# GpSimd waits for the landing of its own gathers at four places of a routed feed-forward stage

**Profile.** One profiled execution on the slowest core, in us unless ns is written; L12 is line 12 of the kernel. 1 busy time (PEld: TensorE's weight loads), 2 busy tenths in 40 slices (PEclk: granted clock), 3 DMA queues, 4 the chain that ended last, 5 costly groups with the idle time before them and its releaser, 6 DMA issues.

```text
span 494.0 us, 11508 instructions
## 1 busy us (share of the span) xinstructions
PE 466.6 (94%) x3407; PEld 401.9 (81%) x3407; DVE 387.3 (78%) x997; ACT 290.9 (59%) x750; POOL 204.7 (41%) x248
## 2 busy tenths in 40 slices
PE   6899999999999999999999999898999887999993
PEld 6689899899999999899899899887987554665552
DVE  5779987987987987987987988768879588556762
ACT  2667666665765765755756757464552455655550
POOL 4327732421521521520520503632620777457773
PEclk9999999999999999999999999998999999999998
DMA  6451310210310210220210096229997345565665
GB/s 189 136 113 50 98 43 5 85 51 0 87 52 0 83 55 0 69 70 0 64 42 0 0 329 225 86 68 296 305 304 224 98 138 155 191 175 162 194 183 168
DMA packets 60662, 56.72 MB, mean 115 GB/s; under 512 B 4896, under 2 KB 57968, under 8 KB 60528
## 3 DMA queue, kind: packets, MB, share of 16 engines
q1 hardware_dynamic: 55984, 45.18, 31.2%
q0 software_dynamic: 3936, 10.55, 7.6%
q10 hardware_dynamic: 704, 0.52, 0.3%
HBM read 45.72 MB, written 16.81 MB: 127 GB/s over the span
## 4 chain that ended last, share of the span: by engine, by line
PE 77%; DVE 9%; POOL 4%; issue 4%; DMA 2%; ACT 2%; DVEq 1%; SPq 0%; POOLq 0%; ACTq 0%
PE bank L997 19%; PE bank L998 18%; PE bank L999 18%; PE bank L1078 6%; PE bank L1399 6%; PE bank L1422 3%; POOL yg L898 2%; PE bank L1003 1%; PE bank L1411 1%; POOL h_row L748 1%; DMA yg<-y_dram,y_slot 1%; DVE gate_of_odd L2121 1%; POOL xs_dram L817 1%; DVE qk_lo L1802 1%; DVE xT L2113 1%
## 5 line engine op out<-in xcount | busy, mean ns | idle before, releaser
L708 POOL TENSOR_TENSOR w_lo<-st_c,w_hi 128x512 fp32r<-128x512 f32 x32 | 41.2, 1288 | 175.1 <-ACT w_hi L1488 175.1
L1525 ACT ACTIVATE prob<-bank,nmax 128x256 f32<-128x256 f32 x128 | 59.6, 471 | 74.1 <-DVE nmax L1810 73.6
L1810 DVE TENSOR_REDUCE nmax<-bank 128x2 f32<-128x512 f32 x64 | 44.0, 688 | 23.9 <-PE bank L999 23.8
L1825 DVE TENSOR_SCALAR prob<-prob,rinv 128x256 f32<-128x256 f32 x128 | 57.5, 490 | 2.3
L1802 DVE SCALAR_TENSOR_TENSOR qk_lo<-bank,b_col,qk_hi 128x512 fp32r<-128x512 f32 x64 | 47.6, 744 | 14.5 <-ACT qk_hi L1517 14.5
L1517 ACT ACTIVATE qk_hi<-bank,b_col 128x512 fp32r<-128x512 f32 x64 | 44.0, 688 | 22.3 <-PE bank L999 20.9
L997 PE MATMUL bank<-hT_hi,w_lo 128*128 128x512 f32 x128 | 51.3, 401 | 1.9 <-DVE qk_lo L1802 1.2
L1399 PE MATMUL bank<-moe_w,xT 128*64 x192 | 46.5, 385 | 5.5 <-DVE gate_of_odd L2121 3.7
L998 PE MATMUL bank<-hT_lo,w_hi 128*128 128x512 f32 x128 | 50.7, 396 | 0.0
L999 PE MATMUL bank<-hT_hi,w_hi 128*128 128x512 f32 x128 | 50.4, 394 | 0.0
L1401 PE MATMUL bank<-gate_of_odd,xT 128*64 128x256 f32 x192 | 46.6, 385 | 0.0
(11 more groups left out here) (288 smaller groups left out, 1505.6 us busy)
## 6 DMA issues: line engine op xcount, KB each, us to landing
y_dram<-ysb SPq DMA_DIRECT2D x24, 256.0 KB, 2.4
moe_w<-in_w_gate SPq DMA_DIRECT2D x8, 512.0 KB, 8.3
moe_w<-in_w_up SPq DMA_DIRECT2D x8, 512.0 KB, 7.8
moe_w<-in_w_down SPq DMA_DIRECT2D x4, 1024.0 KB, 9.1
st_c<-in_wq_codes SPq DMA_DIRECT2D x16, 128.0 KB
st_c<-in_wk_codes SPq DMA_DIRECT2D x16, 128.0 KB
st_c<-in_wv_codes SPq DMA_DIRECT2D x8, 256.0 KB
st_c<-in_wo_codes SPq DMA_DIRECT2D x8, 256.0 KB
```

The lines of the kernel that those rows point to most:

```text
L1525: ex = act.activation(prob[:, i % 4, qt, :], bS[i % 2][:, qt * S:(qt + 1) * S], ACT.Exp, bias=nmax[:, i % 2, qt:qt + 1], scale=-1.0, accum ...
L1810: dve.tensor_reduce(nmax[:, i % 2, :], bS[i % 2][:, :].rearrange("p (q k) -> p q k", q=2), AX.X, ALU.min).then_inc(v_max, 1)
L1825: sc = dve.tensor_scalar(prob[:, j % 4, qt, :], prob[:, j % 4, qt, :], rinv[:, j % 2, qt:qt + 1], None, ALU.mult)
```

**Timings so far.**

| what | before |
|---|---|
| measured, median of 3 | 496.31 us |
| the profiled execution's own time | 495.75 us |
| its span | 494.0 us |
| granted TensorE clock, mean | 0.989 |
| TensorE busy | 466.6 us (94%) |
| VectorE busy | 387.3 us (78%) |
| ScalarE busy | 290.9 us (59%) |
| GpSimd busy | 204.7 us (41%) |
| row gathers, line 870 | 32, mean 1048 ns on GpSimd |
| output gathers, line 898 | 32, mean 994 ns on GpSimd |

**Computes.**

```python
x = x + attention(layernorm(x))                      # 16 heads of 128
x = x + expert_by_token_id(layernorm(x))             # 4 experts
# third part: xs = layernorm(x), 1024 x 256
scores = sigmoid(xs @ router_w.T)                    # 1024 x 32
_, idx = top_k(scores + bias, 4)
w = take_along_axis(scores, idx); w = w / (w.sum(-1) + 1e-20)
out = sum over experts e of  mlp_e(xs) * combine[:, e]
mlp(x) = (silu(x @ wg) * (x @ wu)) @ wd              # 256 -> 128 -> 256
x = x + out + mlp_shared(xs)
```

**Modification.** Four waits are added to GpSimd's program; nothing else differs. Ahead of row gather 4 it waits for gather 3's landing, and ahead of gather 8 for gather 7's. Ahead of the first token gather it waits for the last eight row gathers, and ahead of the fifth for the first four token gathers.

```diff
+ROW_PAUSES = (4, 8)
...
             for n in range(ROWS):
                 wait(pool, t_x, n - STEPS + 1)
+                if n in ROW_PAUSES:
+                    pool.wait_ge(d_g[(n - 1) % STEPS], 16 * ((n - 1) // STEPS + 1))
                 pool.indirect_dma_start(out=xg[:, n % STEPS, :], out_offset=None, in_=h_dram,
                                         in_offset=bass.IndirectOffsetOnAxis(ap=source[:, n:n + 1], axis=0),
                                         bounds_check=T - 1, oob_is_err=False).then_inc(d_g[n % STEPS], 16)
...
             pool.wait_ge(d_x2, 16)
             for t in range(NT):
                 pool.wait_ge(t_gu, SH + 7 + t // 2)
+                if t == 0:
+                    for n in range(ROWS - STEPS, ROWS):
+                        pool.wait_ge(d_g[n % STEPS], 16 * (n // STEPS + 1))
+                if t == HT:
+                    pool.wait_ge(d_xt[0], 16 * HT)
                 pool.indirect_dma_start(out=x_all[:, t, :], out_offset=None, in_=x2_dram,
                                         in_offset=bass.IndirectOffsetOnAxis(ap=dest[:, t:t + 1], axis=0)).then_inc(d_xt[t // HT], 16)
```

**Forecast.** VectorE paces the blocks from about 390 to 418 us, then TensorE, and GpSimd's output gathers the end. Added waits, mostly absorbed, lose 0.5 to 1.5 us, 1 us likely, onto 496.3: 497.3 us, range 494.0 to 501.5.

**Outcome.** Slower: a run takes 1.2% more time than it did.

With the four waits the kernel took 501.27 us (median of 10 runs, 500.53 to 503.00); the kernel before, run beside it, took 495.71 us (10 runs). The ratio is 1.0117, with a 95% interval of 1.0093 to 1.0140: 5.6 us slower. The forecast was 1 us. (The ratios and their intervals are taken over all runs and can differ a little from the quotient of two medians.)

A forecast was written before the change was run, and what follows sets the result against it.

The forecast's parts named there:

- late rows that were to be mostly absorbed: Tiles 4 and 5: tile 5 lands near 393.5 us, block 1 about a microsecond late, mostly absorbed in TensorE's 1.29 us idle.
- a wait put at nothing: Ahead of the token gathers: costs next to nothing, as the store already waited for lands as late as the last row.
- delays set one by one against the same slack: Behind the fourth token gather: about 2.5 us against 3.44 us idle ahead of the output gathers, whose start hardly moves.
- the slot table put at a few tenths: Slot table behind the token gathers: a few tenths of a microsecond can be lost there and at tiles 8 and 9.
- the second pause: Ahead of gather 8: delays gathers about as much as the first; a few tenths can be lost at tiles 8 and 9.
- The idle time of 3.17 us ahead of gather 28: GpSimd idled 3.17 us there for a transpose, slack for the later row gathers running some 3.5 us late.
- The price of one pause: Row gathers: gather 3 lands some 2.8 us after issue, so gather 4 starts 1.7 us late; both pauses some 3.5 us.
- The way to 503 us: Longer TensorE holes around 392 to 397 us cost clock for several blocks; output gathers begin late; slower by over 1%: 0.22.

**Why the prediction was wrong.**

The direction was right and the size was not: 1 us was forecast, 5.6 us were measured (501.27 against 495.71 us). That 501.27 us still lies inside the stated range, up to 501.5, is owed to the width of the range: the terms added up to 1.5 us at most. Four steps failed: late rows that were to be mostly absorbed, a wait put at nothing, delays set one by one against the same slack, and the slot table put at a few tenths.

**The main cause.** GpSimd's gathers had less lead over their readers than the landings that it now waits for, in two places, and each place costs about half. With the two pauses among the row gathers alone the kernel took 499.11 us against 495.79 (3.3 us, ratio 1.0056); with the two waits at the token gathers alone 498.52 (2.7 us, ratio 1.0074). The sum, 6.0 us, is close to the 5.6 of the full change. Each of the two ratios is known to about 0.003, or 1.4 us.

**The early pauses.** The prediction held that late rows would cost block 1 a microsecond, most of which would be absorbed, because TensorE then idled 1.29 us for VectorE, and that the second pause would cost a few tenths. Tiles 4 and 5 did come late, and block 1 started 1.27 us late, counted from block 0. About half of that was absorbed: block 2 started 0.61 us late, and TensorE idled 0.54 us for VectorE ahead of it instead of 1.29. With the row pauses alone nothing was absorbed there (1.70 us late). The second pause then cost far more than a few tenths: block 3 was 1.50 us late and block 6 2.08. GpSimd issues a gather every 1.3 us and did not regain the lead that it had lost, so the rows came late again and again: TensorE waited for them 7 times, 5.8 us in all, against 0.2 us before. The idle time of 3.17 us ahead of gather 28, which the prediction set against the pauses, was used up indeed (0.37 us were left), but it comes at 424.74 us, when block 6 had long begun (414.98). By block 10 TensorE was 2.0 us behind, with the row pauses alone 2.4 us. From there on it had no gaps in which to catch up, and the end went back with the blocks: with the row pauses alone the first output gather, which waits for a stored block, started 1.8 us later, counted from block 0.

The price of one pause was judged somewhat low. A gather's landing was put at 2.8 us from its issue, so that a pause would hold the next gather back by 1.7 us and both by 3.5. The first held it back by 2.2 us, both by 4.7. The Trainium skill (DMA: Bandwidth & Descriptors, Anatomy of one DMA) states a fixed cost of about 2 us per transfer issued from GpSimd, most of it completion, plus bytes over 436 GB/s; for 128 rows of 1 KB that makes an estimate of 2.3 us. The trace's median of 2.8 to 2.9 us is somewhat above it.

**The wait ahead of the token gathers.** The prediction held that it costs next to nothing, since the store that they already wait for lands as late as the last row. That fits the median landing of 2.8 us (427.31 + 2.8 is 430.1 us, before the token gathers' start at 430.81), but the longest of the same line was 5.0. The last row gathers are in flight together with that store, of 1,056 KB: after the change those issued from 425 us on took a median of 5.4 us to land. With the waits at the token gathers alone, the first of them stood 4.42 us for the last row, against 2.5 us for the store in the kernel before, and started 2.2 us later, counted from block 0. With all four waits the store was late as well, so that there the wait adds little to it: the store was issued at 428.75 instead of 425.10, behind block stores that were late themselves, and landed 4.9 us on, near 433.7; the last row was issued at 428.65 and, by the median of 5.4 us, landed near 434.1.

**The slack ahead of the output gathers.** The prediction set 2.5 us of delay from the wait behind the fourth token gather against 3.44 us of idle time, and concluded that the output gathers' start hardly moves. For that wait alone it was right: the kernel then took 497.64 us (ratio 1.0029, interval 0.9996 to 1.0061), and in its shortest execution the first output gather started 0.1 us later, counted from block 0. But the delays add up on one slack. The first token gather came 4.0 us late (434.82 against 430.81), the wait behind the fourth added 2.9 us more (the eighth started at 446.96 against 440.05), and the first output gather moved from 444.88 to 449.03 us.

**The slot table.** It was named as worth a few tenths. VectorE waited 5.05 us for the token tiles, TensorE 3.55 us for VectorE, and TensorE then worked 6 us at a granted clock of 0.56. Together that set the blocks back by 6.16 us. Yet this was not the whole price: with the table read two blocks later, so that the hole was gone, the kernel still took 500.15 us. Nor was it harmless: with none of the waits and only the table held back, the kernel took 502.73 us. The two delays run side by side and meet at the end: there the store of a late block landed at 480.20 us, and GpSimd's own previous gather ended at 480.31 (before the change 472.35 and 472.32). How much each holds in the full change the runs don't settle, as the intervals overlap (1.0091 and 1.0117); the one profile with the later table is of its shortest execution (497.10 us), so where the others lost their time is not shown.

**The clock.** The way to 503 us that the prediction named was a clock lost at TensorE's longer holes around 392 to 397 us. The granted clock of 0.89 that it put there is the mean from 380 to 396 us; from 388 to 400 us it was 1.00, and after the change it was 1.00 from 392 to 397 us as well. It fell elsewhere: to 0.66 from 414 to 418 us, behind a wait of 1.47 us for rows, where block 6 took 5.23 us instead of 5.01, and to 0.56 behind the hole at the slot table.

**What to carry to other kernels.**

A wait for one's own transfer costs its latency once, but an engine that issues transfers at a fixed pace wins the lost lead back only where it would have idled (here at gather 28, too late for the blocks before it): ask how far it is ahead of its readers at every later use, not only at the first. Delays that end in one slack must be summed before they are set against it, and a landing time must be taken from the stretch in which the wait will stand, with the traffic that is there. When two chains meet at the end, removing the wait of one shows little; look whether they were tied before the change, and hold each back alone to see whether the other covers it.

**What the runs showed of the hardware beyond that.**

An output gather issued by GpSimd can be held until a burst of VectorE is over. Such an instruction takes 0.95 us. During 11 adds of VectorE in a row (4.43 us, before the change) the longest took 1.28 us; during 13 (to 487.97 us, after it) one took 2.86 us and ended at 488.79; and during 18 (to 488.65 us, with only the slot table held back) one took 5.63 us and ended at 489.46. The bursts before and after the change:

```profile
475.39 4.43 DVE L2264 SCALAR_TENSOR_TENSOR x_all<-yg,x_all 128x256 f32<-128x256 f32 x11
```

```profile
482.74 5.23 DVE L2272 SCALAR_TENSOR_TENSOR x_all<-yg,x_all 128x256 f32<-128x256 f32 x13
```

In both long cases the gather ended 0.8 us behind the burst. With 11 adds the last gather that met the burst did so too (480.63 against 479.82), but it had begun only 0.46 us before the burst's end. Gathers early in a burst pass: the one at 484.37 us after the change took 1.25 us. The Trainium skill (GPSIMD Engine Reference, 8. Key points) states that GpSimd shares its SBUF interfaces with VectorE and contends with VectorE's instructions that read two SBUF inputs; these adds read two, and the long gathers agree, though no run here takes the adds away. So a late last block costs twice: more outputs wait to be added, and while they are added a gather behind them is held.
